# Layer 0 of a two-layer graph transformer: one opening stage, neighbour sums taken ahead of the graph weights, key pair features as squares of sums

**Trace summary.** One profiled execution on the slowest core, in us unless ns is written; L12 is line 12 of the kernel. 1 busy time (PEld: TensorE's weight loads), 2 busy tenths in 40 slices (PEclk: granted clock), 3 DMA queues, 4 the chain that ended last, 5 costly groups with the idle time before them and its releaser, 6 DMA issues. The chain is left out here.

```text
span 3199.8 us, 37973 instructions
## 1 busy us (share of the span) xinstructions
PE 2523.2 (79%) x10277; PEld 1545.4 (48%) x10277; DVE 1996.5 (62%) x4736; ACT 960.4 (30%) x2456; POOL 1600.8 (50%) x1707
## 2 busy tenths in 40 slices
PE   0854546888359866999999999999995886956993
PEld 0321223333237633666656566665654775534662
DVE  3459997787578321787888878888876886110001
ACT  0310001444022132333342534434251465422220
POOL 0336664777520013677777777777735542023333
PEclk8975666888669987999999999999995998878996
DMA  2225554666310034566665666666643000105653
GB/s 92 74 85 164 166 180 135 200 199 213 90 47 1 1 122 140 170 208 221 209 224 185 224 204 224 200 207 220 207 157 94 1 1 16 53 33 161 206 179 118
DMA packets 213807, 450.33 MB, mean 141 GB/s; under 512 B 47581, under 2 KB 131513, under 8 KB 209032
## 3 DMA queue, kind: packets, MB, share of 16 engines
q0 software_dynamic: 94720, 276.02, 27.9%
q1 hardware_dynamic: 114748, 168.13, 15.4%
q10 hardware_dynamic: 4160, 4.10, 0.4%
HBM read 304.71 MB, written 143.32 MB: 140 GB/s over the span
## 5 line engine op out<-in xcount | busy, mean ns | idle before, releaser
L2190 PE MATMUL ZU<-M,XNT 128*125 128x512 f32 (+1 forms) x1600 | 708.9, 565 | 1.3 <-ACT M L2286 1.3
L398 POOL DMA_INDIRECT G<-support,SRC x416 | 408.3, 982 | 244.9 <-issue 111.9
L2190 PEld LDWEIGHTS ZU<-M,XNT 128*125 128x125 f32 x1600 | 294.6, 187 | 216.4 <-issue 194.0
L2312 ACT ACTIVATE PHI<-ZU,nb 125x256 f32<-125x256 f32 x400 | 188.5, 475 | 437.4 <-DVE nb L2378 423.2
L1919 POOL DMA_INDIRECT kv<-keys_and_values,SRC x272 | 269.9, 992 | 85.4 <-issue 82.0
L1912 POOL DMA_INDIRECT X<-queries,DST x208 | 203.2, 977 | 129.5 <-issue 58.5
L1912 POOL DMA_INDIRECT q<-queries,DST x208 | 206.9, 995 | 72.4 <-issue 58.8
L421 DVE SCALAR_TENSOR_TENSOR G<-G,SAME 128x256 f32<-128x256 f32 x416 | 201.6, 485 | 57.1 <-DMA G<-support,SRC 22.4
L668 PE MATMUL PS<-PHIBUF,QKV 125*32 125x512 f32 x400 | 88.5, 974 | 162.3 <-DVEq L370 162.3
L2233 PE MATMUL UP<-KO,PQT 128*125 128x257 f32 x800 | 208.7, 383 | 9.6 <-DVE ACC L2391 8.0
L2201 PE MATMUL AP<-PHI,XN 125*128 125x256 f32 x800 | 205.6, 378 | 0.0
(11 more groups left out here) (436 smaller groups left out, 5020.7 us busy)
## 6 DMA issues: line engine op xcount, KB each, us to landing
running_sums<-G SPq DMA_DIRECT2D x104, 512.0 KB, 3.2
running_sums<-kv SPq DMA_DIRECT2D x34, 1088.0 KB, 6.4
running_sums<-X SPq DMA_DIRECT2D x18, 1088.0 KB
G<-support,SRC POOLq DMA_INDIRECT x416
keys_and_values<-OUT SPq DMA_DIRECT2D x25, 253.9 KB
kv<-keys_and_values,SRC POOLq DMA_INDIRECT x272, 4.6
rows_by_expert<-zeros SPq DMA_DIRECT2D x8, 500.0 KB
XR<-rows_by_expert SPq DMA_DIRECT2D x8, 500.0 KB
```

The source lines that it names most:

```text
L398: self.nc.gpsimd.indirect_dma_start(out=self.G[:, t, :], out_offset=None, in_=self.table, in_offset=bass.IndirectOffsetOnAxis(ap=self.k.SR ...
L2190: ins = nc.tensor.matmul(ZU[0:P, g % 3, lo:512], XNT[:, c, n * P:n * P + P], M[g // T % 3][:, c, lo:512], start=(c == 0), stop=(c == KC - ...
L2312: nc.scalar.activation(PHI[b][:], ZU[0:P, g % 3, KD:512], ACT.Exp, bias=nb[:, b:b + 1]).then_inc(phi_ready, 1)
```

**Starting point.**

| what | value |
|---|---|
| time, median of 3 runs (lowest to highest) | 3201.58 us (3198.13 to 3204.9) |
| the profiled execution's own time | 3201.69 us |
| its span | 3199.8 us |
| TensorE, VectorE, ScalarE, GpSimd busy in the span | 79%, 62%, 30%, 50% |
| first copy of the turned weights on VectorE, and VectorE's wait before it | 46.1 us, 35.7 us |
| first instruction of the mixing on VectorE, and its wait before it | 202.8 us, 31.1 us |
| copy of the finished key sums | 519.9 us |
| first and last weighing of the queries' denominators | 533.5 us, 807.3 us |
| first instruction of the node stage that waits for its table | 825.1 us |
| first instruction of the next normalisation | 876.1 us |

**Reference program.**

```python
xn = _layernorm(x, axis=-1)
# graph part: neighbours' rows through a weight, summed per destination node
support = xn @ weight
out = segment_sum(take(support, src), dst) + bias
# mixing part: a second-order (Taylor) attention without a softmax
qkv = (xn @ Wqkv.T + bqkv).reshape(B, N, 3, H, D)
v1 = concatenate([ones, v], axis=-1)
qn = _normalize(q) * (scale * temperature)
kn = _normalize(k) * scale
vN = v1 / N
kv_mod = einsum('bhni,bhnj,bhne->bhije', kn, kn, vN)
kv = einsum('bhnd,bhne->bhde', kn, vN)
vsum = sum(vN, axis=-2)
y = 0.5 * einsum('bhni,bhnj,bhije->bhne', qn, qn, kv_mod) \
    + scale ** 2 * einsum('bhnd,bhde->bhne', qn, kv) + scale ** 4 * vsum
y = y[..., 1:] / y[..., :1]
x = x + out + y.reshape(B, N, H * D) @ Wproj.T + bproj
```

**Modification.**

- The blocks that load the weights and that normalise become one block, `stage_prologue`. VectorE goes through the tiles once for the statistics and the normalised rows; TensorE turns the rows, then the weights, and then projects each tile to 768 columns. What is stored as the table for the edges is the normalised rows themselves. The first eight subchunks of the running sums are done in this block, two after each of the first four items of the node search.
- `features` goes. The normalised keys of a tile are turned by TensorE against the identity, kept by ScalarE, multiplied by the 0/1 pair matrix, which gives the sum of the two elements of each pair, and squared by ScalarE. TensorE sums the squares, and the keys and their own squares, against the values. The own squares are taken off again once, at the end (`OWN`), and the pair weights are halved.
- Beside the keys, VectorE now does 28 subchunks, in runs of 7, 6, 6, 4 and 5. Beside the queries there are five places in each half of a group of four tiles, where there were four.
- The node stage adds the tail to each gathered row, turns it, multiplies it by the graph weight on TensorE and adds the result to x, one tile after another.

```diff
-UWW = 1 + DH + DH // 2
+UWW = 1 + 2 * DH
+BLW = UWW + 1 + DH
...
-        weight[:, c] = np.where(o < DH // 2, 0.5, 0.25) / N
+        weight[:, c] = np.where(o < DH // 2, 0.25, 0.125) / N
...
+def stage_prologue(k, s0, last_edges, edges):
...
+                sp.dma_start(wq[:], chunks(a["L0_mix_Wqkv"])).then_inc(weights_loaded, 16)
+                sp.dma_start(wp[:], chunks(a["L0_mix_Wproj"])).then_inc(weights_loaded, 16)
+                for i in range(ITERS):
+                    sp.wait_ge(rows_ready, (i + 1) * B)
+                    sp.dma_start(node_rows(k.sup)[:, i * B:(i + 1) * B, :], XS[:, i % 2 * B:(i % 2 + 1) * B, :]
+                                 ).then_inc(stored[i % 2], 16)
+                sp.dma_start(s0.bias[:], row(a["L0_mix_bqkv"], P)).then_inc(rest_loaded, 16)
...
+                sp.dma_start(s0.WG[:], chunks(a["L0_gnn_weight"])).then_inc(rest_loaded, 16)
...
+                for e in range(AHEAD):
+                    edges.sync(sp, e)
+                sp.wait_ge(rest_loaded, 16 * 9)
+            @block.gpsimd
+            def _(pool):
+                last_edges.pool(pool, 0)
+                pool.wait_ge(stored[0], 16 * 3)
+                pool.wait_ge(stored[1], 16 * 2)
+                for i in range(1, ITERS):
+                    for e in range(2 * i - 2, 2 * i):
+                        edges.pool(pool, e)
+                    last_edges.pool(pool, i)
...
+                for n in range(T):
+                    pe.wait_ge(rows_ready, n + 1)
+                    if n >= 3:
+                        pe.wait_ge(xt_ready, n - 2)
                     for c in range(KC):
+                        ins = nc.tensor.transpose(PS[:, n % 3, c * P:c * P + P], XS[:, n % (2 * B), c * 128:c * 128 + 128],
+                                                  k.IDENT[0:P, 0:P])
                     ins.then_inc(turned, 1)
+                pe.wait_ge(weights_loaded, 32)
+                for q in range(4):
+                    for r in (2 * q, 2 * q + 1):
+                        src = wq[:, r, :] if r < 6 else wp[:, r - 6, :]
+                        for c in range(KC):
+                            at = r % 2 * 256 + c * 128
+                            ins = nc.tensor.transpose(PS[:, 3 + q, at:at + 128], src[:, c * 128:c * 128 + 128], k.IDENT[:])
+                    ins.then_inc(w_turned, 1)
+                pe.wait_ge(w_ready, 1)
+                pe.wait_ge(xt_ready, T)
+                for n in range(T):
+                    for half, (lo, hi) in enumerate(halves):
+                        if n >= 4:
+                            pe.wait_ge(proj_kept, 2 * (n - 4) + half + 1)
+                        for c in range(KC):
+                            ins = nc.tensor.matmul(PS[0:P, n % 4 * 2 + half, 0:hi - lo], XNT[:, c, n * P:n * P + P], W[:, c, lo:hi],
+                                                   start=(c == 0), stop=(c == KC - 1))
+                        ins.then_inc(proj_ready, 1)
...
+                last_edges.prepare(v)
+                edges.begin(v)
+                for q in range(4):
+                    v.wait_ge(w_turned, q + 1)
+                    for r in (2 * q, 2 * q + 1):
+                        out = W[:, :, r * 128:r * 128 + 128] if r < 6 else s0.WPT[:, :, (r - 6) * 128:(r - 5) * 128]
+                        v.tensor_copy(out, PS[:, 3 + q, r % 2 * 256:r % 2 * 256 + 256].rearrange("p (c n) -> p c n", c=KC))
+                v.drain().then_inc(w_ready, 1)
+                last_edges.item(v, 0)
+                for i in range(1, ITERS):
+                    for e in range(2 * i - 2, 2 * i):
+                        edges.sub(v, e // 4, e % 4)
+                    last_edges.item(v, i)
+                last_edges.finish(v)
...
-def features(v, U, PHI, phi_ready):
...
+        PHI = [PHIBUF[0:P, j * PAIRS:(j + 1) * PAIRS] for j in range(12)]
+        KT = [YT[:, 0, j, 0:2 * P] for j in range(2)]
...
+                for e in range(AHEAD, 4 * STEPS):
+                    edges.pool(pool, e)
...
                 def keys_normalised(i):
                     u = UW[i % 2]
+                    own, own_squares = u[:, :, 1:1 + DH], u[:, :, 1 + DH:UWW]
+                    if i >= 2:
+                        v.wait_ge(phi_used, 2 * B * (i - 1))
+                    squared(1, i * B, B, own_squares)
+                    normalised(1, B, own, i)
+                    v.drain()
+                    for b in range(0, ITEM, H):
+                        v.tensor_tensor(own_squares[:, b:b + H, :], own[:, b:b + H, :], own[:, b:b + H, :], ALU.mult)
                     for n in range(i * B, (i + 1) * B):
                         v.tensor_tensor(values(n, 0, D), values(n, 0, D), s0.bias[:, 2 * D:3 * D], ALU.add)
+                    v.drain().then_inc(keys_ready, 1)
...
-                edges.begin(v)
                 keys_normalised(0)
-                e = 0
-                for i in range(ITERS):
-                    for b in range(B):
-                        for half in range(2):
-                            f = 2 * (i * B + b) + half
-                            if f >= 3:
-                                v.wait_ge(phi_used, f - 2)
-                            u = b * H + half * HH
-                            features(v, UW[i % 2][:, u:u + HH, :], PHI[f % 3], phi_ready)
-                            edges.sub(v, e // 4, e % 4)
-                            e += 1
-                        if b == 2 and i + 1 < ITERS:
-                            keys_normalised(i + 1)
+                keys_normalised(1)
+                for i, count in enumerate((7, 6, 6)):
+                    sums(count)
+                    keys_normalised(i + 2)
+                sums(4)
                 queries_squared(0)
                 queries_normalised(0)
+                sums(5)
...
+                v.tensor_copy(OWN[:, :, 0:DH], blocks[:, :, 1 + DH:UWW])
...
+                    v.tensor_tensor(total, total, shifted, ALU.subtract)
...
-                        sums(1)
+                        sums(2)
...
+                def turn_keys(n):
+                    if n % B == 0:
+                        pe.wait_ge(keys_ready, n // B + 1)
+                    if n:
+                        pe.wait_ge(kt_ready, n)
+                    for half in range(2):
+                        for j in range(HH):
+                            ins = nc.tensor.matmul(PS[32 * j:32 * j + 32, 5, half * P:half * P + P],
+                                                      keys_of(n)[:, half * HH + j, 1:1 + DH], k.IDENT[0:P, 0:P],
+                                                   start=True, stop=True)
+                    ins.then_inc(k_turned, 1)
+                def key_pairs(n, half):
+                    if half == 0:
+                        pe.wait_ge(kt_ready, n + 1)
+                    for j in range(HH):
+                        m = 4 * (2 * n + half) + j
+                        if m >= 4:
+                            pe.wait_ge(ksq_ready, m - 3)
+                        nc.tensor.matmul(PS[0:P, KEYBANKS[j], :], KT[n % 2][32 * j:32 * j + 32, half * P:half * P + P],
+                                         s0.pair[32 * j:32 * j + 32, :, :].rearrange("p c n -> p (c n)"), start=True, stop=True
+                                         ).then_inc(kp_ready, 1)
                 def key_sums(n, half):
+                    more = dict(start=False, stop=False, skip_group_check=True)
                     for j in range(HH):
+                        m = 4 * (2 * n + half) + j
+                        pe.wait_ge(ksq_ready, m + 1)
+                        nc.tensor.matmul(PS[32 * j:32 * j + 32, half, :], values(n, (half * HH + j) * DH, DH), PHI[m % 12], **more)
                     for j in range(HH):
+                        key = keys_of(n)[:, half * HH + j, :]
+                        nc.tensor.matmul(PS[32 * j:32 * j + 32, 4, half * BLW:half * BLW + UWW], values(n, (half * HH + j) * DH, DH),
+                                         key, **more)
+                    for j in range(HH):
+                        key = keys_of(n)[:, half * HH + j, :]
+                        ins = nc.tensor.matmul(PS[32 * j:32 * j + 32, 4, half * BLW + UWW:(half + 1) * BLW], key[:, 1:1 + DH],
+                                               key[:, 0:1 + DH], **more)
                     ins.then_inc(phi_used, 1)
                 pe.wait_ge(zeroed, 1)
+                turn_keys(0)
                 for n in range(T):
+                    key_pairs(n, 0)
+                    if n + 1 < T:
+                        turn_keys(n + 1)
+                    if n:
+                        key_sums(n - 1, 1)
+                    key_pairs(n, 1)
+                    key_sums(n, 0)
+                key_sums(T - 1, 1)
...
+                def keep_keys(n):
+                    act.wait_ge(k_turned, n + 1)
+                    nc.scalar.activation(KT[n % 2], PS[:, 5, 0:2 * P], ACT.Copy).then_inc(kt_ready, 1)
+                def key_squares(n, half):
```

(175 more changed lines are left out.)

159 lines of the change are left out of this document (72 added, 87 removed).

**Forecast.** VectorE was taken to pace the key stage, GpSimd's gathers the query stage, and TensorE the new key stage. Terms -128 - 50 + 52 + 29 = -97 gave 3105 us, range 3060 to 3150.

**Effect.** The kernel now needs 2.7% less time.

| | before | after |
|---|---|---|
| time, median of 4 runs (lowest to highest), us | 3202.1 (3198.13 to 3204.9) | 3113.92 (3108.74 to 3117.72) |
| ratio, 95% interval | 1 | 0.9727 (0.9714 to 0.9739) |

The account below looks back on a forecast made before the run.

Parts of the forecast that it names:

- the two largest terms: Key stage, forecast at minus 128 us, and query stage, forecast at plus 52 us.
- the key stage: About 202 to 520 us, paced by VectorE; features move to TensorE and ScalarE: 200 us instead of 328, minus 128.
- the query stage: About 533 to 820 us, paced by GpSimd's gathers; more subchunks remain: 342 us instead of about 290, plus 52.
- the opening: Stage before the keys: smaller projection, one barrier and load wait fewer; ends near 150 us instead of 202, minus 50.
- the node stage: 25 tiles pass two transposes and two more matmuls, about 2.3 us each: 85 us instead of 56, plus 29.
- TensorE would bind the new key stage: Key stage: TensorE expected to bind, about 3.7 us a half tile, 50 times, 185 us, plus 15 before first keys.
- The terms given for half a tile: Key stage: one 1.47 us pair-matmul group, a like sums group, about 1 us of small matmuls and turning: about 3.7.
- 66 subchunks at the bare pace of issue: Query stage: of 68 remaining subchunks some 66 still to be gathered, at 4 x 1.29 us: 342 us.
- TensorE projects fewer columns: Opening: TensorE busy 100 of 116 us; its projection falls from 1024 to 768 columns a tile.
- the exchange between the key banks and ScalarE: Key stage: if this handshake made a half tile cost 6.4 us, stage about 335, time near 3240; slower 0.03.

**Why the prediction was right.**

The kernel went from 3202.1 to 3113.9 us; 3105 was forecast, with a range of 3060 to 3150. The time was right, and so was the mechanism of the two largest terms, the key stage and the query stage. The other two, the opening and the node stage, were wrong by 21 and 24 us in opposite directions. That the time came within 9 us is in part luck.

**The main cause.** The gain has two halves. The new opening stage with its eight of the 104 subchunks of running sums (a subchunk is four gathers on GpSimd and their additions on VectorE), less 5 us that the new node stage costs, makes one: with the old mixing put back beside them the kernel took 3153.0 us, 46 us less than the kernel before in the same comparison. The keys' features, which went from VectorE to TensorE and ScalarE, make the other: with them as well the kernel took another 39 us less. In the traces of these two kernels the key stage went from 313.7 to 207.1 us. But 14 subchunks that had run beside the features now run beside the queries, where GpSimd issues one indirect gather of 128 rows each 1.26 us and sets the pace: that stage went from 283.6 to 352.4 us. The two halves aren't independent: without the eight early subchunks, the new keys kept, 36 us of the gain were lost.

- *VectorE bound the key stage, and taking the features off it would shorten it to about 200 us.* The stage went from 330.7 to 207.1 us. The features by themselves don't do that: with them left out in the kernel before, and nothing put in their place, VectorE had 124 us less to do and the stage became only 30 us shorter, because its 50 subchunks then waited for gathers (76.4 us of waiting in 225 us). The change shortens the stage because it also does only 28 subchunks beside the keys, not 50.
- *TensorE would bind the new key stage, at 3.7 us for half a tile.* By the trace it does: it is busy 152.9 of 160 us in the middle of the stage, at a granted clock of 0.93, and ScalarE waits 43.7 us for it. No run took work from TensorE there. The size came out by luck. The terms given for half a tile, two groups of 1.47 us and 1 us of small matmuls, add up to 3.9 us and not 3.7; it took 3.25 us, so the 50 of them took 162 us and not 185. What came on top is 22 us before the first square, where 15 were forecast, and 23 us from the last square to the first weighing, which the sum left out.
- *The query stage would grow by 52 us, for the gathers.* It grew by 66. The cause was named rightly. When 14 subchunks were moved to the queries in the kernel before and nothing else was changed, the query stage grew by 68 us, the key stage lost 33, and the kernel took 3235.7 us, 1.0% more. When VectorE's late additions were left out of the changed kernel, its busy time fell by more than half and the stage only from 352 to 340 us; when half of the late gathers were left out instead, with every addition kept, it fell to 310 us and GpSimd began to wait for VectorE. The size was off since the new stage was counted as 66 subchunks at the bare pace of issue (342 us, measured 352.4), which leaves out GpSimd's 20.5 us of waiting for VectorE. The old stage, taken as it was measured, had such waits in it (32.9 us).
- *The opening stage would end near 150 us, since TensorE projects fewer columns.* This step failed: it ended at 173.4 us, 29 us earlier than before and not 50. TensorE was done with its projection at 140 us. What set the end is the node search, a chain over the five items of 20 us each: GpSimd gathers the five destination rows of an item (8 us), they land (4 us later), VectorE searches them (8 us), and only then the rows of the next item are named. The change left this chain as it was: the search ended at about 171.5 us in the kernel before and in the changed one. So the most that less work on TensorE could give back were the 31.1 us that VectorE had waited after it, a number that stood in the page before. With the eight subchunks moved back into the mixing the stage ended only 7 us sooner and the rest of the layer took 39 us longer (659 instead of 620 us): in the opening they fill time that the search leaves idle. That kernel took 3150.0 us, so the early subchunks are worth 36 us.
- *The node stage would grow by 29 us, at 2.3 us a tile.* This step failed too: it grew by 5. The forecast counted 25 tiles of 2.3 us one after another (57.5 of its 85 us) and left out the gathers that run beside them. In both kernels GpSimd's 25 gathers of the running sums take 43.3 us of the stage, and the tiles' work, at (791.5 - 755.7)/24 = 1.49 us a tile, runs beside them. Only the time after the last gather grew, from 8.8 to 14.0 us. This is read from the traces; no run tested it.
- *It would be slower if the exchange between the key banks and ScalarE cost 6.4 us for half a tile.* It did not: half a tile took 3.25 us, and the pair matmuls of the key stage waited 11.2 us in all for ScalarE.

The opening came out 21 us dearer than forecast, the node stage 24 us cheaper, the query stage 14 us dearer and the key stage 4 us dearer, and the rest 1 us cheaper: 13 us in the profiled executions, 9 us by the medians. The forecast time is nearer than its terms deserve.

What stays open: how far the mixing could fall with another spread of the subchunks. In the key stage of the changed kernel GpSimd still waits 48 us for VectorE and 15.6 us at the stage's start, which at 5.0 us a subchunk would be some 12 subchunks, an estimate; more of them beside the keys was not tried.

**What to carry to other kernels.**

Where one engine carries a side stream beside several stages, add up that stream by itself (here 416 gathers at 1.26 us, 524 us) and ask for each stage which of the two ends last, the stage's work or its share of the stream. Work taken off the busiest engine then gives back only the difference to the stream, as the 30 us of 124 show, unless the stream is moved as well, into a stage that leaves its engine idle. And a stage can be bounded by a chain of hand-overs and not by its busiest engine. Where an engine waits at a stage's end, look at when its own work before that wait was done: that is the earliest that the stage can end if only the engine it waits for gets faster. Here the search with its gathers was done at about 171.5 us before and after, whatever the projection took.

**What the runs showed of the hardware.**

- An indirect gather of 128 rows of 1 KB keeps GpSimd busy 0.98 us, with a gap of 0.28 to 0.30 us before the next, whether VectorE is quick or slow: 952 ns with VectorE's additions left out, 979 ns with them, 995 ns with half of the gathers left out. The Trainium skill, "DMA: Bandwidth & Descriptors", section "SWDGE vs HWDGE vs iDMA", says that for DMAs issued from GpSimd a core of that engine computes the descriptors in software; the traces agree in that the cost lies on GpSimd for each gather, and it did not shrink when half of them were left out (995 ns). The gather of destination rows of 1.6 KB on 125 partitions in the opening took 1.19 to 1.40 us.
- TensorE's granted clock over the query stage was 0.85 to 0.86 where the stage took 284 to 286 us, and 0.80 to 0.81 where the same 1148 records were spread over 352 to 362 us, in the changed kernel and, with the deferral alone, in the kernel before. It cost next to nothing there: TensorE was busy 239.57 us for these records before and 242.35 us in the changed kernel, and gathers set the pace.
